# Half of each context pair loaded from ScalarE's queue

## The diff under test

For pairs 5 to 31 the second half of the transfers (one of 1,024 KB, for the last pair two of 512 KB) is issued by ScalarE on its own queue: for pair 5 after ScalarE's copy of pair 0's keys, and for pair i + 5 after its copies of pair i's keys and of the probabilities of pair i - 1. The first halves, pairs 0 to 4 and all other loads stay with SyncE.

```diff
+        def context_rows(i, first, n):
+            row = 2 * KMAIN
+            return d["ctx"][i][:, first * row:(first + n) * row].rearrange("p (e c n) -> p e c n", c=2, n=KMAIN)
+
+        def load_piece(engine, i, piece):
+            pieces, loaded = (PARTS, k_loaded[i % SLOTS]) if i < PAIRS - 1 else (PIECES, piece_loaded)
+            n = EC // pieces
+            engine.dma_start(K[:, i % SLOTS, piece * n:(piece + 1) * n, :, :], context_rows(i, piece * n, n)).then_inc(loaded[piece], 16)
+
+        def pieces_of(i, queue):
+            n = PARTS if i < PAIRS - 1 else PIECES
+            return range(n) if i < SLOTS and queue == 0 else () if i < SLOTS else range(n // 2 * queue, n // 2 * (queue + 1))
...
             def load_pair(i):
 
                 wait(sp, ct_filled, i - SLOTS + 1)
 
-                pieces, loaded = (PARTS, k_loaded[i % SLOTS]) if i < PAIRS - 1 else (PIECES, piece_loaded)
-                n = EC // pieces
-                for piece in range(pieces):
-                    sp.dma_start(K[:, i % SLOTS, piece * n:(piece + 1) * n, :, :], context_rows(i, piece * n, n)).then_inc(loaded[piece], 16)
+                for piece in pieces_of(i, 0):
+                    load_piece(sp, i, piece)
...
             copy_ct(0)
+            for piece in pieces_of(SLOTS, 1):
+                load_piece(act, SLOTS, piece)
...
                 for step, n in ((numerators, i - 1), (copy_ct, i), (copy_pt, i - 1)):
                     if n < PAIRS:
                         step(n)
+                if i + SLOTS < PAIRS:
+                    for piece in pieces_of(i + SLOTS, 1):
+                        load_piece(act, i + SLOTS, piece)
```

More of the change, by code:

```diff
@@ L295, in _ @@
             sp.dma_start(WKV[:, :, :], d["wkv"]).then_inc(wkv_loaded, 16)
-            def context_rows(i, first, n):
-                row = 2 * KMAIN
-                return d["ctx"][i][:, first * row:(first + n) * row].rearrange("p (e c n) -> p e c n", c=2, n=KMAIN)
             def load_pair(i):
                 wait(sp, ct_filled, i - SLOTS + 1)
-                pieces, loaded = (PARTS, k_loaded[i % SLOTS]) if i < PAIRS - 1 else (PIECES, piece_loaded)
-                n = EC // pieces
-                for piece in range(pieces):
-                    sp.dma_start(K[:, i % SLOTS, piece * n:(piece + 1) * n, :, :], context_rows(i, piece * n, n)).then_inc(loaded[piece], 16)
+                for piece in pieces_of(i, 0):
+                    load_piece(sp, i, piece)
             sp.dma_start(KL[:, :, :, :], d["ctxl"]).then_inc(lasts_loaded, 16)
```

## What the kernel has to compute

```python
def _L0_xattn_ref(Q, K, Wq_d, W_qk, Wkv_d, Wv_u):
    C_q = Q @ Wq_d
    C_kv = K @ Wkv_d                                   # K: (64, 257, 1024) -> (64, 257, 64)
    CqWqk = (C_q @ W_qk).reshape(b, n, H, LKV)
    scores = einsum('bnhl,bkl->bhnk', CqWqk, C_kv) / sqrt(LKV)
    attn = softmax(scores, axis=-1)
    V_up = (C_kv @ Wv_u).reshape(b, nkv, H, HD)
    return einsum('bhnk,bkhd->bnhd', attn, V_up)

x = x + _L0_xattn_ref(layernorm(x), ctx_4096, ...)
x = x + _L0_attn_ref(layernorm(x), ...)
x = x + _L0_ffn_ref(layernorm(x), ...)
```

## Where the time went without the edit

| | before |
|---|---|
| time, median of 3 runs | 292.04 us |
| time of the profiled execution | 288.25 us |
| its span (slowest core) | 286.4 us |
| TensorE busy | 251.9 us (88%) |
| ScalarE busy | 80.5 us (28%) |
| K<-ctx transfers | 62 of 1,024 KB, 4 of 512 KB, all on one queue |
| share of K<-ctx in the chain that ended last | 46% |
| bytes read from HBM | 74.27 MB |

### Its profile

How to read it: one execution, slowest core, us unless ns; L and a number is a source line. 1 busy time by engine, 2 the same in 40 slices (tenths; PEclk the granted TensorE clock), 3 DMA queues, 4 the chain that set the end, 5 groups by cost and what they waited for, 6 DMA issues and landing times.

```text
span 286.4 us, 5302 instructions; the slowest of 8 cores (280.8 to 286.4 us)
## 1 busy us (share of the span) xinstructions
PE 251.9 (88%) x2117; PEld 169.2 (59%) x2117; DVE 106.5 (37%) x320; ACT 80.5 (28%) x215; POOL 29.2 (10%) x99
## 2 busy tenths in 40 slices
PE   0389999999898898898899979998899899898994
PEld 0368556555555555555566546665556699896751
DVE  0613112421243141133225331431323449778542
ACT  1104121221121211122121212222122067765352
POOL 7200000000000000000000013000000720000020
PEclk9999999999999999999999979999999799999798
DMA  7999999999999999999999999999999800000003
GB/s 137 322 340 334 303 354 333 347 343 338 343 327 339 346 342 343 333 343 322 352 338 346 340 323 312 340 355 332 335 336 282 214 21 2 0 3 0 0 2 146
DMA packets 12856, 75.66 MB, mean 264 GB/s; under 512 B 1696, under 2 KB 2080, under 8 KB 4896
## 3 DMA queue, kind: packets, MB, share of 16 engines
q1 hardware_dynamic: 12832, 75.32, 79.2%
HBM read 74.27 MB, written 1.05 MB: 263 GB/s over the span
## 4 chain that ended last, share of the span: by engine, by line
DMA 49%; PE 40%; DVE 5%; ACT 2%; POOL 2%; issue 2%; SPq 1%; DVEq 0%; ACTq 0%
DMA K<-ctx 46%; PE CT_PS L988 15%; DMA X<-x 3%; PE S_PS L1010 2%; PE S_PS L1195 2%; PE CT_PS L1092 2%; PE CTX_PS L1041 1%; PE GEN_PS L1195 1%; PE S_PS L1056 1%; DVE K L643 1%; PE C_PS L1015 1%; PE S_PS L1099 1%; PE S_PS L981 1%; POOL WSUM L381 1%; PE CT_PS L1063 1%
## 5 line engine op out<-in xcount | busy, mean ns | idle before, releaser
L988 PE MATMUL CT_PS<-K,WKV 128*64 128x256 f32 x1024 | 125.5, 387 | 14.0 <-DMA K<-ctx 13.0
L988 PEld LDWEIGHTS CT_PS<-K,WKV 128*64 128x64 f32 x1024 | 72.2, 138 | 49.2 <-ACT CT L807 11.0
L470 DVE TENSOR_REDUCE NEGMAX<-S_PS 128x1 f32<-128x257 f32 x32 | 13.5, 420 | 94.0 <-PE S_PS L1010 94.0
L814 ACT ACTIVATE PR<-S_PS,NEGMAX 128x257 f32<-128x257 f32 x32 | 15.3, 477 | 96.7 <-DVE NEGMAX L470 96.7
L807 ACT COPY CT<-CT_PS 128x256 f32<-128x256 f32 x32 | 11.9, 373 | 53.6 <-PE CT_PS L988 53.6
L397 POOL COPY PL<-PR 128x1 f32<-128x1 f32 x32 | 5.9, 184 | 181.6 <-DVE PR L480 181.6
L1010 PE MATMUL S_PS<-CT,QB 128*128 128x257 f32 x64 | 21.7, 421 | 0.1
L1010 PEld LDWEIGHTS S_PS<-CT,QB 128*128 128x128 f32 x64 | 9.6, 190 | 9.6 <-issue 9.2
L487 DVE TENSOR_TENSOR PD<-PT_PS,CONSTS 32x512 f32<-32x512 f32 x8 | 5.4, 679 | 26.0 <-PE PT_PS L1030 26.0
L1041 PE MATMUL CTX_PS<-PT,C 128*64 128x64 f32 x256 | 14.5, 234 | 0.0
L1023 PEld LDWEIGHTS PT_PS<-CONSTS,PR 128*128 128x128 f32 x64 | 6.5, 143 | 13.0 <-issue 9.2
(11 more groups left out here) (250 smaller groups left out, 287.5 us busy)
## 6 DMA issues: line engine op xcount, KB each, us to landing
K<-ctx SPq DMA_DIRECT2D x62, 1024.0 KB, 26.3
K<-ctx SPq DMA_DIRECT2D x4, 512.0 KB, 26.3
X<-x SPq DMA_DIRECT2D x2, 512.0 KB, 6.9
out<-XN SPq DMA_DIRECT2D x4, 256.0 KB, 2.3
WA<-wa SPq DMA_DIRECT2D x1, 784.0 KB, 26.8
TAPB<-taps SPq DMA_DIRECT2D x1, 616.0 KB, 17.8
WQ<-wq SPq DMA_DIRECT2D x1, 512.0 KB, 8.3
WQK<-wqk SPq DMA_DIRECT2D x1, 512.0 KB, 9.7
```

The source lines that it names most:

```text
L470: V.reduce_max(NEGMAX[:, i % 2:i % 2 + 1], S_PS[i % 2][:, 0:NKV], AX.X, negate=True).then_inc(max_made, 1)
L814: A.activation(PR[:, i % 2, :], S_PS[i % 2][:, 0:NKV], ACT.Exp, bias=NEGMAX[:, one], scale=1.0, accum_out=SUMS[:, one]).then_inc(exp_made, 1)
L988: last = mm(CT_PS[i % 2][c * LKV:(c + 1) * LKV, 0:KMAIN], WKV[:, e, :], K[:, i % SLOTS, e, c, :], start=e == 0, stop=e == EC - 1)
```

## Expected

The prediction took the keys' stage as bound by DMA. A keys' end 9.7 us later, less about 1 us hidden behind the keys, was put at 8.5 us on top of 292 us: 300.5 us, range 289 to 305 us.

## Measured

New time over old: 1.0219, so slower.

| | before | after |
|---|---|---|
| time, median of 20 runs | 290.38 us | 297.55 us |
| ratio, 95% interval | 1 | 1.0219 (1.0192 to 1.0245) |
| time of the profiled execution | 288.25 us | 292.08 us |
| its span | 286.4 us | 290.3 us |
| TensorE waits for K (largest row) | 13.0 us | 21.9 us |

The change makes the kernel slower by 2.2% (1.9 to 2.5%), some 6.3 us. The medians hold executions in which one die's clock fell; the ratio leaves them out and is the number to go by. The two profiled executions differ by 3.9 us in span. What follows the keys takes 67.2 us on the slowest core of before and 64.8 us on that of the change, and the first matmul on K starts at 27.4 and 23.9 us; both vary as much from core to core within either trace (64.7 to 67.2 us, and 22.7 to 27.4 us). The keys' end moved by 6.3 us on the slowest core and by 5.2 us in the median of the eight cores.

The account below looks back on a forecast made before the run.

Parts of the forecast that it names:

- The stage is bound by the transfers and the second queue adds no rate: Keys' stage: DMA at 339 to 340 GB/s, about 6.2 us a pair; the change removes no byte.
- The early stall is absorbed: Middle of the keys' stage: a few us of early stall cost nothing, as TensorE has 1.1 us of slack per pair.
- ScalarE's later issue costs nothing: Keys' stage: ScalarE's own issues, late by one copy, lie in its idle time.
- ScalarE's half meets an almost empty queue and lands 6.2 us after its issue, four pairs ahead of need: Keys' stage: ScalarE's halves land about 6.2 us after issue, while SyncE's wait behind some four pairs of backlog.
- If both queues share the engines evenly: Keys' stage: condition under which ScalarE's halves land early and first halves pace TensorE at 6.2 us a pair.
- Once ScalarE's last half has landed, SyncE's queue still holds about three first halves, so four pairs are left from 208.7 us: Keys' end: first halves land every 3.1 us, TensorE needs 5.04 us a pair; end at 228.9 us, 9.7 us later.
- About 1 us is won back behind the keys, as a wait for weights is then hidden: After the keys: about 1 us off the loss, since what waits for the weights behind the keys is hidden.
- The rival: packets of two queues overlap and the transfers run 6% faster: Loading of 190 us: shortened by 11 us, less 8.5 us, giving about 288 us; chance of faster 0.15.
- The other one, service in order of issue over both queues: Keys' stage: ScalarE's halves served in order of issue, time stays at 292 us; chance of within 1% 0.15.

## Looking back

### Why the prediction was right in direction and range, and what in it was off

The prediction was 300.5 us, 8.5 us or 2.9% above the 292.04 us of before, with the keys' end as the place of the loss. Measured: a ratio of 1.0219 (1.0192 to 1.0245), about 6.3 us. The main cause is the order in which K lands at the end. All of K is there at the same time as before (217.6 against 217.9 us), but TensorE gets pair 29, the third from the end, at 209.2 us in place of 202.1 us. From there 8.4 us of transfers are left instead of 15.8 us, while TensorE's work on the last three pairs takes some 16 us in either case, so it ends 7.9 us behind the last byte instead of 1.3 us. Start to end: 209.31 + 16.15 = 225.46 us against 202.26 + 16.94 us, which holds a wait of 0.58 us, = 219.20 us; that is 6.3 us, as much as was measured. These are the slowest cores; in the median of the eight cores pair 29 starts at 206.4 us in place of 200.4 us and the keys end 5.2 us later (222.5 against 217.3 us), with the last byte at 215.9 against 216.1 us.

- *The stage is bound by the transfers and the second queue adds no rate.* Held: 335, 341, 330 and 338 GB/s in four stretches of 24 us, against 330 to 343 before, with the engines in use all the time. The Trainium skill says the same in DMA: Bandwidth & Descriptors, "Issuing engines are not separate DMA queues": transfers of several issuing engines run on the same 16 DMA engines and save only issue time. The traces agree.
- *The early stall is absorbed.* Held, though the stall is larger than "a few us": TensorE was busy 35.4 us of the 48 us from 27 to 75 us, against 46.7 us before. With the second queue used for pairs 5 to 23 alone, the stall is still there (38.7 us busy of the 48) and the ratio is 1.0023 (0.9999 to 1.0047). Moved near the end, by using the queue for pairs 24 to 31 alone, the ratio is 1.0304 (1.0253 to 1.0355).
- *ScalarE's later issue costs nothing.* Held: with one queue and the second halves issued as late as in the change, the ratio is 0.9997 (0.9975 to 1.0019).
- *ScalarE's half meets an almost empty queue and lands 6.2 us after its issue, four pairs ahead of need.* Wrong. The first one, on an empty queue, took 11.6 us: its queue's first packet moved 3.7 us after the issue, and the rest was shared with SyncE's queue. The queue did not stay empty either: when the half of pair 29 was issued at 184.5 us, those of pairs 27 and 28 were still to land, and it took 19.0 us; the median is 18.5 us. The lead is not four pairs but less than one: ScalarE's half of pair 29 landed 5.7 us before SyncE's.
- *If both queues share the engines evenly.* They do: from 99 to 123 us SyncE's queue moved 557 packets with 4.06 MB and ScalarE's 556 with 4.03 MB. The Trainium skill (DMA: Bandwidth & Descriptors, "Queues, rings and completion order") has each DMA engine take turns between its queues, a packet at a time. The trace agrees, with the numbers just given.
- *Once ScalarE's last half has landed, SyncE's queue still holds about three first halves, so four pairs are left from 208.7 us.* This is the term that was mis-sized, as it rests on the empty queue. ScalarE's last piece landed at 215.7 us and SyncE's at 217.6 us; no three halves were left. The first half of pair 28 landed at 203.3 us, not at 208.7 us, and TensorE's last wait ended at 209.31 us with three pairs left, not four. The sum gave 9.7 us (and 8.7 us less the 1 us below, which was put at 8.5 us) where 6.3 us were measured. The rest of the term stood up: too little time left behind the late half, against TensorE's fixed work per pair. That work was counted at 5.04 us, up to 46.77 us, where the next pair starts only at 47.04 us, which gives 5.13 us; the last three pairs took 5.4 us each.
- *About 1 us is won back behind the keys, as a wait for weights is then hidden.* Not seen. The weight sums on GpSimd start 3.0 us after the keys' end in both traces (222.2 and 228.5 us); they stand behind the last pair in GpSimd's own order, so later keys push them along. What follows the keys takes 65.7 us before and 65.3 us after in the median of the cores, no difference beside a scatter of 64.7 to 67.2 us.
- *TensorE's clock*, which the prediction does not name, does not explain the cost. The mean granted clock was 0.86 to 0.93 on the eight cores in the early stall (1.00 before), but 1.00 on all of them from 195 us on, as before. The four cores that also had 1.00 from 171 to 195 us end their keys at 221.7 to 222.6 us, where the same four ended at 217.2 to 218.9 us before.
- *The rival: packets of two queues overlap and the transfers run 6% faster.* It fell, with the same rates as above. (Its sum was off too: 292 us less 11 us plus 8.5 us is 289.5 us, not about 288 us.) The other one, service in order of issue over both queues, fell too: ScalarE's halves, issued after SyncE's, landed before them.

How long K must go in order for the loss to vanish was shown in steps: last four pairs in order 1.0137 (1.0101 to 1.0173), last eight 1.0023. What was not shown is what two queues cost with no lead between them. Splitting all pairs from the first on was to give that, but ScalarE's queue took a lead of some 5 us all the same, at a ratio of 1.0221. And when ScalarE took the first halves, the ones wanted first, its lead was 13.5 us and the ratio 1.0248 (1.0204 to 1.0292), no better than the change; why the lead depends on that is open. So the runs show that the second queue costs when it is used up to the end, and the trace shows it as a late first half with the last byte on time; a run in which both halves land together, which would leave no other reading, is missing.

### What to carry to other kernels

When a stage is bound by transfers, count not only the bytes but what is left to compute when each byte lands: a second queue that delivers some tiles early delivers the next-needed ones late, and that is free in the middle and paid in full at the end. Use a second queue for order-free or early work, and let the last tiles come in the order of use on one queue, for as many as the consumer needs to catch up (here eight pairs, at under 1 us each). To see it in a trace, compare the last landing with the consumer's end: a gap that widens while the last landing stays is a matter of order, not of bandwidth.

### What the runs showed of the hardware that was not expected

A 1 MB transfer on a queue with nothing in front of it, next to a backlogged queue, took 11.3 to 13.8 us to land, about twice the 6.2 us that half of 340 GB/s would give: 11.3, 12.4 and 11.4 us in the kernel that shares only pairs 24 to 31, 11.6 us for the first in the change, 13.8 us for the first with the halves exchanged. The packets of the first of these, issued at 142.7 us, tell why. From 142.7 to 146.7 us (packets, MB, share of time; q1 is SyncE's queue, q10 ScalarE's):

```profile
q1 hardware_dynamic: 189, 1.38, 101.8%
...
K<-ctx ACTq DMA_DIRECT2D x1, 1024.0 KB, 11.3
```

From 147 to 154 us:

```profile
q10 hardware_dynamic: 161, 1.19, 53.0%
q1 hardware_dynamic: 153, 1.12, 43.1%
```

For 4 us none of the new queue's packets moves, then the two queues share evenly. In the six kernels with a second queue its first packet moved 3.7 to 4.4 us after the issue (on the slowest core of each). SyncE's transfer for the same pair took 39.4 us.

The queues take turns by packets, not by bytes. In the kernel with both queues from pair 0, small transfers (17 KB and twice 128 KB) stood between two of 1 MB on SyncE's queue. The landings of these two were 14.9 us apart; in that time SyncE's queue moved 437 packets with 1.83 MB and ScalarE's 426 packets with 3.10 MB. A steady lead of one queue over the other was then kept for more than 150 us.
